# Contracting over every fourth column instead of over blocks of 128, in a transformer block with float32 weights

### What is the reference?

```python
# x (4,512,512); q_w,k_w,v_w,o_w (512,512); W1,W3 (2048,512); W2 (512,2048); c (4,512); wmod (512,3072)
mod = (silu(c) @ wmod).reshape(4, 6, 1, -1)
sa, ca, ga, sb, cb, gb = (mod[:, i] for i in range(6))
ga, gb = (sign(g) * maximum(abs(g), 0.25) for g in (ga, gb))      # sign(0) = 1
h = layernorm(x) * (1 + ca) + sa
q, k, v = heads(h @ q_w.T + q_b), heads(h @ k_w.T + k_b), heads(h @ v_w.T + v_b)   # 16 heads of 32
qp, kp = elu(q) + 1, elu(k) + 1
kv = einsum('bhsd,bhse->bhde', kp, v)
z = einsum('bhsd,bhd->bhs', qp, kp.sum(axis=2))[..., None]
attn = einsum('bhsd,bhde->bhse', qp, kv) / (z + 1e-6)
x = x + ga * (attn @ o_w.T + o_b)
h = layernorm(x) * (1 + cb) + sb
x = x + gb * (fwht(silu(h @ W1.T) * (h @ W3.T)) @ W2.T)           # fwht over 2048, / sqrt(2048)
```

### What was edited?

Contraction step kt now takes the columns (or model dimensions) 4i + kt, i = 0 to 127, instead of 128 kt + i, for h, h2 and the k, v, q, W1 and W3 weights (not o_w and W2). The rearrangement is made where the transposes read: they take every fourth element of a row. The weights are loaded in 4 transfers of 512-byte runs each. The key weight is loaded by blocks of 128 rows; one such block, transposed, gives 128 outputs of all four contraction steps, and the first key tile waits for all four blocks. q gets a view of its own (raw2, where raw0 lies), and its own semaphore counts.

```diff
-        raw1 = put("raw1", [P, KT, D], F32, r_q)
+        raw1 = put("raw1", [P, D // Q32, P], F32, r_q)
...
+        raw2 = put("raw2", [P, D // Q32, P], F32, r_a)
...
-        fraw = [put(f"fraw{i}", [P, KT, GH], F32, r_xa + i * FW) for i in range(2)]
+        fraw = [put(f"fraw{i}", [P, GH // Q32, P], F32, r_xa + i * FW) for i in range(2)]
...
+        def columns(ap, kt):
+            return ap.rearrange("p (c k) -> p k c", k=KT)[:, kt, :]
+        def run_of(w_ap, q):
+            return w_ap[:, P * q:P * (q + 1)].rearrange("(v j) i -> j v i", j=Q32)
+        def run_at(tile, q):
+            return tile[Q32 * q:Q32 * q + Q32, :, :]
+        def block_columns(tile):
+            return tile[:, :, :].rearrange("p v (i k) -> p k v i", k=KT)
...
             def load_weight(i):
                 n, _ = raw_slot[i]
+                if i != OW:
+                    for q in range(NQ):
+                        sp.dma_start(run_at(raw_of[i], q), run_of(w_dram[i], q)).then_inc(ld_raw[n][0], 16)
+                    return
                 for kt in range(KT):
                     for q in range(NQ):
                         sp.dma_start(blocks_at(raw_of[i], q, kt), blocks_of(w_dram[i], q, kt)).then_inc(ld_raw[n][kt], 16)
...
             def load_f(m, w_ap):
-                for kt in range(KT):
-                    for q in range(NQ):
-                        sp.dma_start(blocks_at(fraw[m], q, kt), blocks_of(w_ap, q, kt)).then_inc(ld_f[m], 16)
+                for q in range(NQ):
+                    sp.dma_start(run_at(fraw[m], q), run_of(w_ap, q)).then_inc(ld_f[m], 16)
...
-                sp.dma_start(raw0[:, :, k * P:(k + 1) * P],
-                             k_w[:, k * P:(k + 1) * P].rearrange("(o p) i -> p o i", p=P)).then_inc(ld_k[k], 16)
+                sp.dma_start(raw0[:, k, :], k_w[k * P:(k + 1) * P, :]).then_inc(ld_k[k], 16)
...
-                        mm = nc.tensor.transpose(tr[tr_at[key] % 2][:, t * P:(t + 1) * P], src[:, t, kt * P:(kt + 1) * P], ident[:, :])
+                        mm = nc.tensor.transpose(tr[tr_at[key] % 2][:, t * P:(t + 1) * P], columns(src[:, t, :], kt), ident[:, :])
...
-                        pe.wait_ge(w_ready, KT * w + kt + 1)
+                        pe.wait_ge(w_ready, KT * w + (KT if kind == "k" else kt + 1))
...
-                    mm = nc.tensor.matmul(o[:, at + m * NB:at + (m + 1) * NB], rows[:, m * P:(m + 1) * P], sel[:, :], start=True, stop=True)
+                    mm = nc.tensor.matmul(o[:, at + m * NB:at + (m + 1) * NB], columns(rows, m), sel[:, :], start=True, stop=True)
...
-            def key_weight(kt):
-                pe.wait_ge(ld_k[kt], 16)
-                if kt == 3:
+            def key_weight(o):
+                pe.wait_ge(ld_k[o], 16)
+                if o == 3:
                     pe.wait_ge(mod_ready, 2)
-                for o in range(KT):
-                    mm = nc.tensor.transpose(k_bank[kt][:, o * P:(o + 1) * P], raw0[:, o, kt * P:(kt + 1) * P], ident[:, :])
+                for kt in range(KT):
+                    mm = nc.tensor.transpose(k_bank[o][:, kt * P:(kt + 1) * P], columns(raw0[:, o, :], kt), ident[:, :])
                 mm.then_inc(k_tr, 1)
...
-                nc.vector.transpose(wtr[:, kt, :], raw_of[i][:, kt, :]).then_inc(w_tr, 1)
+                block = raw_of[i][:, kt, :] if i == OW else block_columns(raw_of[i])[:, kt]
+                nc.vector.transpose(wtr[:, kt, :].rearrange("p (v j) -> p v j", j=Q32),
+                                    block.rearrange("p (v j) -> p v j", j=Q32) if i == OW else block).then_inc(w_tr, 1)
...
-            def key_weight(kt):
-                ps = k_bank[kt][:, :]
-                dve.wait_ge(k_tr, kt + 1)
-                nc.vector.tensor_copy(w_hi[KW][:, kt, :], ps).then_inc(w_hi_done, 1)
-                dve.wait_ge(w_hi_done, kt + 1)
-                nc.vector.tensor_tensor(w_lo[KW][:, kt, :], ps, w_hi[KW][:, kt, :].bitcast(F32), ALU.subtract).then_inc(w_ready, 1)
+            def key_weight(o):
+                ps = k_bank[o][:, :].rearrange("p (k n) -> p k n", n=P)
+                hi, lo = (w[KW][:, :, o * P:(o + 1) * P] for w in (w_hi, w_lo))
+                dve.wait_ge(k_tr, o + 1)
+                nc.vector.tensor_copy(hi, ps).then_inc(w_hi_done, 1)
+                dve.wait_ge(w_hi_done, o + 1)
+                nc.vector.tensor_tensor(lo, ps, hi.bitcast(F32), ALU.subtract).then_inc(w_ready, 1)
...
-                nc.vector.transpose(ftr[:, :, :], fraw[which][:, :, :]).then_inc(f_tr, 1)
+                nc.vector.transpose(ftr[:, :, :].rearrange("p k (v j) -> p k v j", j=Q32),
+                                    block_columns(fraw[which])).then_inc(f_tr, 1)
```

More of the change, by code:

```diff
@@ L211, in build @@
         ld_wmx = sem("ld_wmx")
-        ld_raw = [[sem(f"ld_raw{i}_{k}") for k in range(KT)] for i in range(2)]
+        ld_raw = [[sem(f"ld_raw{i}_{k}") for k in range(KT if i == 2 else 1)] for i in range(3)]
         ld_chunk = sem("ld_chunk")
@@ L311, in build @@
         pj_order, tr_order, exp_order = list(pj_at), list(tr_at), list(exp_at)
-        raw_of = {VW: raw1, QW: raw0, OW: raw0}
-        raw_slot = {VW: (1, 1), QW: (0, 1), OW: (0, 2)}
+        raw_of = {VW: raw1, QW: raw2, OW: raw0}
+        raw_slot = {VW: (1, NQ), QW: (0, NQ), OW: (2, NQ)}
         w_dram = {KW: k_w, VW: v_w, QW: q_w, OW: o_w}
@@ L1064, in weight_transpose @@
                 n, loads = raw_slot[i]
-                dve.wait_ge(ld_raw[n][kt], 16 * NQ * loads)
+                dve.wait_ge(ld_raw[n][kt if i == OW else 0], 16 * loads)
                 if i >= 2:
                     dve.wait_ge(w_ready, KT * (i - 1) + kt + 1)
-                nc.vector.transpose(wtr[:, kt, :], raw_of[i][:, kt, :]).then_inc(w_tr, 1)
-            def key_weight(kt):
-                ps = k_bank[kt][:, :]
-                dve.wait_ge(k_tr, kt + 1)
-                nc.vector.tensor_copy(w_hi[KW][:, kt, :], ps).then_inc(w_hi_done, 1)
-                dve.wait_ge(w_hi_done, kt + 1)
-                nc.vector.tensor_tensor(w_lo[KW][:, kt, :], ps, w_hi[KW][:, kt, :].bitcast(F32), ALU.subtract).then_inc(w_ready, 1)
+                block = raw_of[i][:, kt, :] if i == OW else block_columns(raw_of[i])[:, kt]
[8 more added lines that the diff above has]
+                nc.vector.tensor_tensor(lo, ps, hi.bitcast(F32), ALU.subtract).then_inc(w_ready, 1)
             def weight_to_lo(i, kt):
@@ L1301, in _ @@
                     if t == 0 and b == NB - 1:
-                        dve.wait_ge(ld_f[0], 16 * KT * NQ)
+                        dve.wait_ge(ld_f[0], 16 * NQ)
                         dve.wait_ge(val_dve, dve_at[("q", b, TT - 1)] + 1)
@@ L1325, in _ @@
             nc.vector.tensor_tensor(f1_lo[0][:, :, :], ftr[:, :, :], f1_hi[0][:, :, :].bitcast(F32), ALU.subtract).then_inc(f_lo, 1)
-            dve.wait_ge(ld_f[1], 16 * KT * NQ)
+            dve.wait_ge(ld_f[1], 16 * NQ)
             ffn_transpose(1, 1)
@@ L1372, in ffn @@
                     if i == 0 and more and wb <= b < wb + 2:
-                        dve.wait_ge(ld_f[b - wb], 16 * KT * NQ * (g + 2))
+                        dve.wait_ge(ld_f[b - wb], 16 * NQ * (g + 2))
                         ffn_transpose(2 * g + 2 + b - wb, b - wb)
```

### What does the profiler show before the change?

The page is one execution under the profiler, slowest core; times in us unless marked ns, Lnnn a source line. Parts: engine busy times, 40 slices in busy tenths (PEclk is TensorE's granted clock), DMA queues, the critical chain, the costliest instruction groups (busy, mean ns, idle before and its releaser), DMA issues.

```text
span 866.1 us, 10691 instructions
## 1 busy us (share of the span) xinstructions
PE 806.7 (93%) x3577; PEld 643.3 (74%) x3577; DVE 474.6 (55%) x686; ACT 276.2 (32%) x437; POOL 404.4 (47%) x301
## 2 busy tenths in 40 slices
PE   6896599899899689999999999999999999999997
PEld 3673378578577467878888888888888888888885
DVE  4789559789689896644434434434434333433333
ACT  3656356357256224342112212212212212212111
POOL 4337253884884683672532542442442342353232
PEclk9899699999899899999999999999999999999999
DMA  8873531532456326511200300200300300000112
GB/s 235 168 152 77 137 97 25 127 93 37 110 130 161 94 78 173 119 26 33 42 0 26 48 2 21 48 3 1 66 7 0 63 9 0 24 0 0 49 51 96
DMA packets 166140, 56.87 MB, mean 66 GB/s; under 512 B 146764, under 2 KB 148816, under 8 KB 166104
## 3 DMA queue, kind: packets, MB, share of 16 engines
q1 hardware_dynamic: 166104, 56.42, 26.7%
HBM read 43.79 MB, written 12.60 MB: 65 GB/s over the span
## 4 chain that ended last, share of the span: by engine, by line
PE 76%; DVE 15%; issue 3%; ACT 3%; POOL 2%; DMA 1%; SPq 0%; POOLq 0%; DVEq 0%; ACTq 0%
PE bank L544 24%; PE bank L546 24%; PE bank L545 24%; DVE c_tr L359 3%; DVE c_pp L359 3%; DVE val L1114 2%; PE bank L645 1%; DVE xa L1050 1%; DMA xa<-_attn_hidden_states_dram 1%; DVE ot L1175 1%; PE bank L582 1%; POOL h_lo L1442 1%; DVE xt L368 1%; DVE stats L1037 1%; DMA w_hadamard_scratch<-c_tr 0%
## 5 line engine op out<-in xcount | busy, mean ns | idle before, releaser
L375 POOL TENSOR_TENSOR x1res<-x1res,ot 128x512 f32<-128x512 f32 x126 | 163.2, 1295 | 197.6 <-DVE ot L1353 187.4
L544 PE MATMUL bank<-h_hi,f_hi 128*128 128x512 f32 x512 | 202.2, 395 | 6.9 <-DVE ot L1175 3.2
L546 PE MATMUL bank<-h_hi,f_lo 128*128 128x512 f32 x512 | 201.4, 393 | 0.0
L545 PE MATMUL bank<-h_lo,f_hi 128*128 128x512 f32 x512 | 201.2, 393 | 0.0
L1353 DVE TENSOR_TENSOR ot<-bank,gb_bc 128x512 f32<-128x512 f32 x128 | 87.9, 691 | 97.3 <-POOL x1res L375 59.5
L1367 DVE TENSOR_TENSOR hid<-bank,gate 128x512 f32<-128x512 f32 x64 | 44.2, 691 | 167.6 <-PE bank L546 166.7
L544 PEld LDWEIGHTS bank<-h_hi,f_hi 128*128 128x128 f32 x512 | 96.5, 188 | 30.3 <-DVE ot L1175 3.7
L546 PEld LDWEIGHTS bank<-h_hi,f_lo 128*128 128x128 f32 x512 | 96.4, 188 | 21.8
L545 PEld LDWEIGHTS bank<-h_lo,f_hi 128*128 128x128 f32 x512 | 96.5, 189 | 21.6
L999 ACT ACTIVATE gate<-bank 128x512 f32<-128x512 f32 x64 | 38.3, 598 | 231.0 <-PE bank L546 231.0
L544 PE MATMUL bank<-f_hi,hd_hi 128*128 128x512 f32 x256 | 100.0, 391 | 0.0
(11 more groups left out here) (163 smaller groups left out, 1248.9 us busy)
## 6 DMA issues: line engine op xcount, KB each, us to landing
fraw<-in_L_ffn_W_dram SPq DMA_DIRECT2D x256, 32.0 KB, 1.9
wmx<-in_L_wmod_dram SPq DMA_DIRECT2D x4, 1024.0 KB, 5.1
c_raw<-in_L_ffn_W_dram SPq DMA_DIRECT2D x64, 64.0 KB, 2.6
w_hadamard_scratch<-c_tr SPq DMA_DIRECT2D x8, 512.0 KB, 4.0
xt<-_attn_hidden_states_dram SPq DMA_DIRECT2D x16, 256.0 KB, 3.3
x_scratch<-xt SPq DMA_DIRECT2D x16, 256.0 KB, 3.1
x1res<-x_scratch SPq DMA_DIRECT2D x4, 1024.0 KB, 6.7
f2raw<-w_hadamard_scratch SPq DMA_DIRECT2D x8, 512.0 KB, 3.6
```

Source lines behind the costliest of these rows:

```text
L375: eng.tensor_tensor(xr, xr, ot[:, t % 2, :], ALU.add).then_inc(added, 1)
L544: nc.tensor.matmul(o, l_hi, r_hi, start=first, stop=False)
L545: nc.tensor.matmul(o, l_hi, r_lo, start=False, stop=False)
L546: return nc.tensor.matmul(o, l_lo, r_hi, start=False, stop=last)
```

### How fast was the old version?

| | |
|---|---|
| median of 3 runs | 867.33 us (866.96 to 868.37) |
| the profiled execution | 867.85 us, span 866.1 us |
| busy: TensorE, VectorE, ScalarE, GpSimd | 806.7 (93%), 474.6, 276.2, 404.4 us |
| mean granted TensorE clock | 0.972 |
| TensorE busy from 330 to 800 us (feed-forward) | 468.04 of 470.00 us |
| DMA packets | 166140, 56.87 MB; 146764 of them under 512 bytes |
| loads of W1 and W3 | 256 transfers of 32.0 KB listed, 1.9 us to landing |
| chain that ended last | PE 76%, DVE 15%, issue 3%, ACT 3%, POOL 2%, DMA 1% |

### Did it help?

Slower: a run takes 1.1% more time than it did.

The changed kernel takes 876.43 us (median of 4 runs, 875.8 to 878.31) against 867.14 us before (4 runs, 865.33 to 868.37): a ratio of 1.0109, 95% interval 1.0095 to 1.0124, so about 9.3 us slower. That lies inside the stated range of 867.3 to 877 us, just under its upper end. The profiled execution after took 878.31 us, the longest of the four, with a span of 876.6 us.

The account below looks back on a forecast made before the run. It took TensorE to set the time mostly, with the key weight's new order on the path: 2.1 + 0.5 x 1.4 (clock) + 0.5 (strided transposes) = 3.3 us, so 870.6 us, range 867.3 to 877.

Parts of the forecast that it names:

- Fewer transfers save nothing: Weight loads of W1, W3, q and v: nothing on the path waits for them, so larger transfers shorten nothing.
- The key tiles start later, by nine matmuls at 0.23 us, 2.1 us: First key tile: no matmul before about 26.5 us, all twelve left instead of three, on a path without slack; 2.1 us.
- The clock, taken at half a chance of 1.4 us, 0.7 us in the sum: TensorE after a gap of about 3 us: seven or eight matmuls 0.43 us apart would cost 1.4 us, weighted 0.5.
- Strided reads, allowed 0.5 us in all: Transposes reading every fourth element may slow: four on VectorE on the path, those of h on TensorE in part; 0.5 us.
- The rival, that the shorter issue queue would let VectorE's waits shrink: VectorE's later waits: 10 to 14 us less issue time shrinks them by over 2.1 us, for 865 us; faster: chance 0.11.

Follow-up runs that it names:

- the old key order: Changed kernel, but the key weight is again transposed and split one contraction step at a time, so the first key tile starts on the first step: 873.94 us.
- both edits: Changed kernel with the key weight again split one contraction step at a time and adjacent columns for the modulation rows: 868.71 us, ratio to before 1.0031.

### Why was the prediction right in direction and too small?

**The outcome and its main cause.** The change makes the kernel 9.3 us slower (876.43 us against 867.14 us, ratio 1.0109, interval 1.0095 to 1.0124). Two things make up most of it. The first is that every fourth column is read where it sits on the path, above all by the 32 small matmuls that turn the modulation rows into columns: with these reads made adjacent again, by letting ScalarE rearrange the rows as it copies them, and nothing else changed, the kernel took 871.52 us, 4.9 us less. The second is that the first key tile waits for the whole key weight: this wait alone, put into the kernel before, took it to 871.54 us, 4.9 us above the 866.66 us beside it. With both undone the changed kernel took 868.71 us. With VectorE's strided transposes undone too (their weights then don't match the order of h, but the work is the same) it took 866.79 us against 867.15 us before (ratio 1.0003, interval 0.9986 to 1.0019). The predicted 870.6 us had 3.3 of the 9.3 us; the measured time still lies inside the range of 867.3 to 877 us.

**Fewer transfers save nothing: right.** No engine waited for the weight loads before, in the feed-forward part or for v and q. After the change the packets went from 166140 to 99707, and the kernel with all three costs undone takes the time of the one before (the interval runs from 1.2 us less to 1.6 us more).

**The key tiles start later, by nine matmuls at 0.23 us, 2.1 us: right.** Without the wait the changed kernel's first key tile starts at 25.96 instead of 29.01 us and reaches VectorE 4.43 us earlier (30.16 instead of 34.59 us); of this, 2.5 us is clock, and the rest, 1.9 us, is the matmuls that could not overlap with the splitting. The prediction let the tile start at about 26.5 us; it started 2.5 us later than that, since h came 2.1 us late, for which the prediction had no term.

**The clock, taken at half a chance of 1.4 us, 0.7 us in the sum: a term mis-sized. It cost 2.5 us.** After a gap of 3.26 us the first key tile ran at the lower of TensorE's two levels, 1.2 GHz, from its first matmul on, for 13 matmuls that came 0.43 us apart. With three spare matmuls in the gap the same tile ran at 0.23 us apart, and took 3.08 us instead of 5.58. The Trainium skill, "TensorE: Matmul & The Clock Gate", "HAM oscillation — how this bites in real kernels", says that TensorE's clock drops when waits leave gaps between bursts of matmuls; the traces agree at this place. The prediction weighed the fall as an even chance where all three traces with the wait and an unfilled gap show it, and it took the length of the slow stretch from one with seven slow matmuls, where the changed kernel had 13. The longer stretch goes with the strided modulation reads: with these made adjacent, and a gap of 2.82 us, eight matmuls were slow and the clock cost 1.6 us; with the wait alone in the kernel before it was 1.6 us too. Why the stretch gets longer was not tried.

**Strided reads, allowed 0.5 us in all: the step that failed.** The prediction looked at VectorE's transposes and the transposes of h, and left out the matmuls that read the modulation rows, although the diff touches them. Each of their weight loads went from 192 to 329 ns, and a group of 16 from 1.85 to 3.78 and 3.67 us. Both groups are on the path. The first delays h by 1.9 us: the first modulated tile is at 20.26 instead of 18.16 us, of which 0.1 us is the strided transposes of h ahead of it. By lengthening the slow stretch it costs up to 0.9 us more. The second costs 1.82 us and then 1.45 us more, since the clock fell behind it: seven matmuls came 0.43 us apart with no gap before them, and with the reads made adjacent they came 0.23 us apart. The stretch from that group to the next normalisation is 33.30 us before and with adjacent reads, and 36.57 us in the changed kernel. With the modulation reads made adjacent the changed kernel got 4.9 us faster, and with the wait undone 2.5 us; where the other had been undone already, 5.2 and 2.8 us. So in the changed kernel these reads cost more than the wait that the prediction took for the main cost.

**VectorE's transposes.** They went from 0.70 to 1.09 us and from 1.24 to 2.03 us. Undone, they gave 1.3 us in the stretch of the value and query weights and 0.8 us at the first W1 (1.93 against 1.16 us in the chain); by the medians 1.9 us (868.71 to 866.79 us, intervals that overlap). What they cost against the kernel before is not shown. In the changed kernel's own trace the 1.3 us can't be seen: the stretch takes 61.11 us, and 61.08 before. One reading is that the clock gave it back. Before, TensorE's clock fell after a wait of 2.24 us ahead of the value tiles, and the granted clock from 40 to 50 us was 0.83. In the changed kernel the wait is 1.92 us, and the clock stayed at 1.00 there. But the shorter wait doesn't explain that: with all three costs undone the wait was 2.23 us, and the clock stayed up all the same, while with the old key order, or with the adjacent modulation columns, the wait was 1.91 us and the clock fell (0.83 from 40 to 50 us). In these last two the stretch from VectorE's first row on a key tile to the first store of the W2 transform took 60.84 and 60.91 us, with slow transposes and slow clock together, no more than the 61.08 us before. Only with fast transposes and the clock up did it take 59.65 us.

**Why the stride costs.** The elements are 4 bytes, so every fourth is 16 bytes on. The Trainium skill, "SBUF — State Buffer", "Door 1: The DMA port swizzle", says that SBUF gives full bandwidth for repeated reads of one 16-byte line and that "each access that crosses to a new line pays a penalty". That strided reads are slower here (1.7 times for the weight load at 192 and 329 ns, 1.6 for the transpose at 1.24 and 2.03 us) agrees with that. The same passage puts the stride that is free at four float32 elements; here four is already dear, and the measurement decides. That the line is the mechanism was not tried: no run used a stride of two. The factor is not one number either: the transposes of h2 on TensorE, with the same stride, load in 208 ns instead of 140.

**The rival, that the shorter issue queue would let VectorE's waits shrink: wrong.** VectorE's waits for the store of the W2 transform went from 9.9 to 8.8 us in all, where more than 2.1 us was needed.

**What stays open.** Single executions scatter by 2 us or more (the kernel with both edits ran from 865.94 to 873.08 us). Part of it is where the clock falls: in the profiled execution of the changed kernel the feed-forward matmuls behind the last residual add began at half clock, and the rest of the span was 1.9 us longer than in the other kernels. So the parts are firm at their places in the traces, while their shares of the 9.3 us are known only to 1 or 2 us: by the medians, the wait undone gave 2.5 us in the changed kernel, and 4.9 us when put into the kernel before.

### What carries over to other kernels?

A layout that makes transfers larger is paid for by every instruction that reads it: list all of them, the small ones on the path first, and take the price of a float32 read with a stride of four from the instruction that makes it. Here VectorE's transposes took 1.6 times as long and the groups of small matmuls 2.0 times (3.67 against 1.85 us), but eight transposes in a row on TensorE only 1.1 times (1.12 against 1.03 us). If a rearrangement is needed, give it to an instruction that takes it free, here ScalarE's copy out of PSUM. An order of transposes that finishes everything at once, instead of one contraction step after another, costs the overlap (2 us here) and, through the gap that it leaves, TensorE's clock (another 1.6 to 2.5 us).

### What was not expected of the hardware?

- ScalarE reads PSUM with a stride of 16 bytes at the adjacent speed: 128x512 in 598 ns, against 597 ns.
- TensorE's clock fell at the end of a group of 16 slow weight loads with matmuls of 4 columns, or within three matmuls behind it, with no gap right before or behind the group: 0.86 granted on average from 113.5 to 126 us, in all three traces with the strided reads. In the five with the same group at 1.85 instead of 3.67 us it stayed at 1.00.
- At the first such group the clock falls in all eight traces, and the slow stretch is longer with the strided reads: the granted clock was 0.50 from 18.0 to 24.5 us in the changed kernel, and from 19.5 to 22.5 us before.
- A VectorE transpose of 32x32 blocks that reads with the stride takes 1.6 times as long, for 1024 and for 512 elements a partition alike (1.24 to 2.03 us, 0.70 to 1.09 us).
